# Vision cross-attention of a two-layer decoder: three-term output products, a weight fold spread over the attention steps, and a mask built in the stage before

### What is the reference?

```python
q = (text_hidden @ Wq)   # 16 heads of 128
k = (vision_tokens @ Wk) # 8 heads, each used by two heads of q
v = (vision_tokens @ Wv)
scores = einsum('bhtd,bhsd->bhts', q, k) / sqrt(128)
scores = where(vision_mask, scores, -inf)
attn = nan_to_num(softmax(scores, axis=-1))
out = einsum('bhts,bhsd->bhtd', attn, v)   # heads joined
x = x + out @ Wo
```

### Which lines change?

Three things are changed. The vo products are now kept as a high and a low f32r part and the output product of a unit is twelve f32r products instead of four f32 ones; for this DVE makes a low part of the weighed values of every unit (`low_o`), ahead of `masked` in its list, and `maxima` moves behind `copy_pT`. The fold is made in pairs of heads: three pairs first, the other thirteen one in each of the steps 0 to 12, at the end of the body of each engine. The mask is made by DVE in four pieces in the steps 12 to 15 of stage 4. Because the arenas are laid out anew, some of the weights of stage 6 are loaded after the last fold, some after the last projection, and some in stage 6.

```diff
+                def make_mask(g):          # stage 4, DVE, at the head of steps 12 to 15
+                    nc.vector.tensor_copy(mask_f, bits).then_inc(mask_made, 1)
+                    nc.vector.tensor_reduce(any_on[:, of], mask_f, AX_X, ALU.max).then_inc(mask_made, 1)
+                    nc.vector.tensor_scalar(mask_f, mask_f, -1.0, BIG, ALU.add, ALU.mult).then_inc(mask_made, 1)
+                    nc.vector.tensor_tensor(mask[:, of, :], mask_f, any_on[:, of].unsqueeze(2).to_broadcast([P, QUAD, P]),
+                                            ALU.mult).then_inc(mask_made, 1)
...
-            fold_ops = [("vo", h) for h in range(H)] + [("qk", h) for h in range(H)]
+            FIRST = 3
+            order = [("qk", 0), ("qk", 1), ("qk", 2), ("vo", 0), ("qk", 3), ("vo", 1), ("qk", 4), ("vo", 2), ("qk", 5), ("vo", 3), ("qk", 6),
+                     ("vo", 4), ("qk", 7), ("vo", 5), ("vo", 6), ("vo", 7)]
...
             # PE
+                def fold(f):
+                    kind, pair = order[f]
+                    if f > FIRST:
+                        pe.wait_ge(fold_lo, f)
...
                 def project(p):
+                    if p < 16:
+                        pe.wait_ge(fold_lo, made_by["qk", h // 2])
...
                 def weigh(u):
-                    wait_past(pe, o_sb, u)
+                    wait_past(pe, o_low, u)
...
-                    for h in range(QUAD):
-                        m = nc.tensor.matmul(b_y[b // 2][:, b % 2 * D:b % 2 * D + D], oT[:, h, :], fold[:, QUAD * q + h, :],
-                                             start=(opens and h == 0), stop=(closes and h == QUAD - 1), skip_group_check=True)
+                    terms = [(o_hi, vo_hi, h) for h in range(QUAD)] + [(o_hi, vo_lo, h) for h in range(QUAD)] + [(o_lo, vo_hi, h) for h in range(QUAD)]
+                    for j, (part, wt, h) in enumerate(terms):
+                        if j == 2 * QUAD:
+                            pe.wait_ge(o_low, u + 1)
+                        m = nc.tensor.matmul(b_y[b // 2][:, b % 2 * D:b % 2 * D + D], part[:, h, :], wt[:, QUAD * q + h, :],
+                                             start=(opens and j == 0), stop=(closes and j == len(terms) - 1), skip_group_check=True)
...
                         project(i + 4)
                     if on(3):
                         project_y(i - 3)
+                    if FIRST + i < len(order):
+                        fold(FIRST + i)
...
             # ACT
                     if on(-4):
                         copy_proj(i + 4)
+                    if FIRST + i < len(order):
+                        high_fold(FIRST + i)
...
             # DVE
+                def low_o(u):
+                    dve.wait_ge(o_sb, u + 1)
+                    wait_past(dve, o_used, u)
+                    nc.vector.tensor_tensor(o_lo, bank_q[b_oT], f32(o_hi), ALU.subtract).then_inc(o_low, 1)
...
+                    if on(3):
+                        low_o(i - 3)
                     if on(0):
                         masked(i)
-                        maxima(i)
                     if on(2):
                         copy_pT(i - 2)
+                    if on(0):
+                        maxima(i)
+                    if FIRST + i < len(order):
+                        low_fold(FIRST + i)
...
             # SP
+                sync.wait_ge(folded, len(order))
                 load_weights(sync, 6)
...
+                sync.wait_ge(pj, UNITS)
+                load_weights(sync, 7)
```

More of the change, by code:

```diff
@@ L160, in build_decoder @@
                   (o4_bias, A["o4_bias"]), (decay4, A["decay4"])]
-        c5 = carver(arena[0])
+        FOLD5_AT = 3208
+        FQ_LOW_AT = FOLD5_AT + 2 * H * D
+        c5 = carver(arena[1])
+        c5(FOLD5_AT)
         wqT5 = c5(H * D, "p (h k) -> p h k", h=H)
+        wo5 = c5(H * D, "p (h n) -> p h n", h=H)
+        kept_at = work.shape[1] - NB * ROW
+        c5 = carver(work[:, kept_at:])
+        mask_u8 = c5(NB * P // 4).bitcast(U8)
+        mask_f = c5(T4, "p (b t) -> p b t", b=QUAD)
         wkT5 = c5(KVH * CD, "p (h c) -> p h c", h=KVH)
         wvT5 = c5(KVH * CD, "p (h c) -> p h c", h=KVH)
-        wo5 = c5(H * D, "p (h n) -> p h n", h=H)
+        any_on = work[:, kept_at - 280 - 4 * 3 * QUAD - NB:kept_at - 280 - 4 * 3 * QUAD]
+        mask = arena[0][:, 10240 - NB * P // 2:10240].bitcast(BF16).rearrange("p (b t) -> p b t", b=NB)
         loads5 = [(wqT5, A["wqT5"].rearrange("(h p) k -> p h k", p=P)), (wkT5, A["wkT5"].rearrange("(h p) c -> p h c", p=P)),
@@ L172, in build_decoder @@
         wd6 = c6(EB * D, "p (e n) -> p e n", e=EB)
-        loads6 = []
+        UNDER_FQ, UNDER_O = 4, 5
+        loads6, loads6_late, loads6_last = [], [], []
         for m, name in enumerate(("wg", "wu")):
-            loads6 += [(wgu6[:, 0:E, :, m, :], A[f"L1_ffn_{name}"].rearrange("e (k p) i -> p e k i", p=P)),
+            src = A[f"L1_ffn_{name}"].rearrange("e (k p) i -> p e k i", p=P)
+            loads6 += [(wgu6[:, UNDER_O:E, :, m, :], src[:, UNDER_O:E]),
                        (wgu6[:, E:EB, :, m, :], A[f"{name}_s"].rearrange("e (k p) i -> p e k i", p=P))]
-        loads6 += [(wd6[:, 0:E, :], A["L1_ffn_wd"].rearrange("e p n -> p e n")),
-                   (wd6[:, E:EB, :], A["L1_ffn_wd_s"].rearrange("(e p) n -> p e n", p=P))]
-        loads = [None, loads1, loads2, loads3, loads4, loads5, loads6, []]
+            loads6_late += [(wgu6[:, 0:UNDER_FQ, :, m, :], src[:, 0:UNDER_FQ])]
+            loads6_last += [(wgu6[:, UNDER_FQ:UNDER_O, :, m, :], src[:, UNDER_FQ:UNDER_O])]
+        loads6_late += [(wd6[:, E:EB, :], A["L1_ffn_wd_s"].rearrange("(e p) n -> p e n", p=P)),
+                        (wd6[:, 0:E, :], A["L1_ffn_wd"].rearrange("e p n -> p e n"))]
+        loads = [None, loads1, loads2, loads3, loads4, loads5, loads6, loads6_late, loads6_last]
         router_in = top.enter_context(nc.semaphore("router_in"))
@@ L183, in build_decoder @@
         y_rows = nc.dram_tensor("y_rows", ((2 * NB + TILES) * P, D), F32).ap()
-        kept_at = work.shape[1] - NB * ROW
         h_kept_rows = work[:, kept_at:kept_at + NB * ROW].rearrange("p (b d) -> p b d", b=NB)
@@ L205, in build_decoder @@
         counts_ps = b_route[:, logit_at + 2 * GE:logit_at + 2 * GE + E]
-        w_in = [None] + [top.enter_context(nc.semaphore(f"w{s}_in")) for s in range(1, 7)]
+        w_in = [None] + [top.enter_context(nc.semaphore(f"w{name}_in")) for name in (1, 2, 3, 4, 5, 6, "6_late", "6_last")]
         def load_weights(sync, s):
-            if s > stages:
+            if min(s, 6) > stages:
                 return
@@ L1537, in stage4 @@
             setup, x_bias = sem("setup"), sem("x_bias")
+            mask_in, mask_made = sem("mask_in"), sem("mask_made")
             block = blocks.enter_context(nc.Block())
@@ L1550, in _ @@
                 load_weights(sync, 5)
+                sync.dma_start(mask_u8, A["mask"]).then_inc(mask_in, 16)
                 pad_rows(sync, 6, E + 1)
@@ L1665, in copy_v @@
                                             v4_bias.rearrange("p (h e) -> p h e", h=H), ALU.add).then_inc(v_sb, 1)
+                def make_mask(g):
+                    of = slice(QUAD * g, QUAD * g + QUAD)
+                    bits = mask_u8.rearrange("p (b t) -> p b t", b=NB)[:, of, :]
+                    dve.wait_ge(mask_in, 16)
+                    wait_past(dve, mask_made, 4 * g)
+                    nc.vector.tensor_copy(mask_f, bits).then_inc(mask_made, 1)
+                    dve.wait_ge(mask_made, 4 * g + 1)
+                    nc.vector.tensor_reduce(any_on[:, of], mask_f, AX_X, ALU.max).then_inc(mask_made, 1)
+                    dve.wait_ge(mask_made, 4 * g + 2)
+                    nc.vector.tensor_scalar(mask_f, mask_f, -1.0, BIG, ALU.add, ALU.mult).then_inc(mask_made, 1)
+                    dve.wait_ge(mask_made, 4 * g + 3)
+                    nc.vector.tensor_tensor(mask[:, of, :], mask_f, any_on[:, of].unsqueeze(2).to_broadcast([P, QUAD, P]),
+                                            ALU.mult).then_inc(mask_made, 1)
                 dve.wait_ge(setup, 4)
                 def body(i, on):
+                    if NB - NG <= i < NB:
+                        make_mask(i - NB + NG)
                     if on[0]:
@@ L1795, in stage5 @@
             w = carver(work)
[L1796 to L1799, removed]
+            vo_parts = nc.alloc_sbuf_tensor_at("fold_vo_parts", [P, 2 * H * D], F32R, offset=work_at)
+            vo_hi, vo_lo = (vo_parts[:, at:at + H * D].rearrange("p (h n) -> p h n", h=H) for at in (0, H * D))
+            fq_hi = nc.alloc_sbuf_tensor_at("fold_qk_high", [P, NQK], F32R, offset=work_at + 8 * H * D)[:, :].rearrange("p (k h c) -> p k h c", k=KD, h=H)
+            fq_lo = [nc.alloc_sbuf_tensor_at(f"fold_qk_low{k}", [P, H * CD], F32R, offset=even_at + 4 * at)[:, :].rearrange("p (h c) -> p h c", h=H)
+                     for k, at in enumerate((0, FQ_LOW_AT))]
```

(108 more changed lines are left out.)

### Where does the old version spend its time?

One profiled execution on the slowest core, in us unless ns is written; L12 is line 12 of the kernel. 1 busy time (PEld: TensorE's weight loads), 2 busy tenths in 40 slices (PEclk: granted clock), 3 DMA queues, 4 the chain that ended last, 5 costly groups with the idle time before them and its releaser, 6 DMA issues. The chain is left out here.

```text
span 1482.2 us, 28139 instructions
## 1 busy us (share of the span) xinstructions
PE 1341.5 (91%) x7986; PEld 1060.8 (72%) x7986; DVE 1051.1 (71%) x3488; ACT 796.5 (54%) x2289; POOL 624.1 (42%) x624
## 2 busy tenths in 40 slices
PE   5887899999999999799889998799999999988992
PEld 2565677777777777578767776678888888866882
DVE  4887688888888888658678887544546555566564
ACT  3344566666666666566367776455545545431230
POOL 4442566666666666244434344011221323223352
PEclk9999999999999999899989999899999999999996
DMA  7002000000000000190099100430000100002456
GB/s 265 16 0 89 3 7 7 4 5 6 4 4 5 5 4 6 59 319 15 7 349 322 48 1 2 139 95 0 15 1 1 37 9 11 19 11 77 114 160 213
DMA packets 57619, 90.82 MB, mean 61 GB/s; under 512 B 5408, under 2 KB 52000, under 8 KB 56096
## 3 DMA queue, kind: packets, MB, share of 16 engines
q1 hardware_dynamic: 53680, 79.06, 16.9%
q0 software_dynamic: 3840, 10.56, 1.9%
HBM read 76.95 MB, written 46.86 MB: 84 GB/s over the span
## 5 line engine op out<-in xcount | busy, mean ns | idle before, releaser
L2131 POOL TENSOR_TENSOR arena_odd<-arena_odd,work 128x512 f32<-128x512 f32 x64 | 66.5, 1038 | 235.9 <-DVE work L2064 235.8
L1986 ACT ACTIVATE arena_odd<-arena_odd,work 128x128 f32<-128x128 f32 x256 | 99.6, 390 | 118.1 <-DVE work L2055 118.1
L1027 ACT ACTIVATE work<-bank,work 128x128 f32<-128x128 f32 x256 | 113.8, 454 | 58.0 <-DVE work L1117 58.0
L1077 DVE CUSTOM_DVE_ANT_0 work<-work 128x128 f32<-128x128 f32 x512 | 127.6, 303 | 13.6 <-ACT work L1015 5.7
L1923 PE MATMUL bank<-work,arena_odd 128*128 128x256 f32 x512 | 121.2, 379 | 1.4 <-ACT arena_odd L1993 1.4
L929 PEld LDWEIGHTS bank<-ident,work 128*128 128x128 f32 x768 | 88.4, 141 | 43.1 <-issue 43.0
L929 PE MATMUL bank<-ident,work 128*128 128x128 f32 x768 | 106.5, 275 | 4.8 <-POOL work L1214 3.2
L2049 DVE TENSOR_TENSOR arena_odd<-bank,arena_odd 128x512 f32<-128x512 f32 x64 | 44.3, 691 | 93.5 <-PE bank L1899 93.4
L1923 PEld LDWEIGHTS bank<-work,arena_odd 128*128 128x128 f32 x512 | 96.3, 189 | 17.4 <-ACT arena_odd L1993 2.7
L1890 PE MATMUL bank<-h_parts,fold_qk_parts 128*128 128x512 f32 x384 | 103.9, 407 | 4.1 <-DVE h_parts L2034 4.1
L1614 POOL TENSOR_TENSOR work<-work 128x512 f32<-128x512 f32 x64 | 67.8, 1081 | 91.5 <-DVE work L1649 91.5
(11 more groups left out here) (296 smaller groups left out, 3810.7 us busy)
## 6 DMA issues: line engine op xcount, KB each, us to landing
h_rows<-in_pad_rows SPq DMA_DIRECT2D x16, 2080.0 KB, 32.4
work<-h_rows SPq DMA_DIRECT2D x48, 130.0 KB, 2.4
x_resid<-in_x SPq DMA_DIRECT2D x4, 512.0 KB, 5.4
arena_even<-in_L_xattn_Wq SPq DMA_DIRECT2D x1, 2048.0 KB, 7.7
arena_even<-in_L_xattn_Wo SPq DMA_DIRECT2D x1, 2048.0 KB, 16.3
arena_odd<-in_L_ffn_w_gate_up SPq DMA_DIRECT2D x1, 2048.0 KB, 8.6
arena_odd<-in_wqT SPq DMA_DIRECT2D x1, 2048.0 KB, 8.8
arena_odd<-in_L_xattn_Wo SPq DMA_DIRECT2D x1, 2048.0 KB, 11.3
```

Of the source, the lines that this page charges most:

```text
L1027: a = nc.scalar.activation(prob[:, q % 2, h, :], bank[b_S][:, h * P:h * P + P], ACT.Exp, bias=nmx[:, g:g + 1], scale=rq[:, g:g + 1], accum ...
L1077: t = nc.vector.tensor_tensor_reduce(junk[:, h, :], v, v, 1.0, 0.0, ALU.mult, ALU.add, ssq[:, QUAD * q + h:QUAD * q + h + 1])
L1986: a = nc.scalar.activation(prob[:, u % 4, h, :], prob[:, u % 4, h, :], ACT.Exp, bias=nmx[:, u % 4, h:h + 1], accum_out=z[:, u % 4, h:h + 1])
```

### How long did it take before?

| what | value |
|---|---|
| median of 3 runs | 1484.36 us (1481.18 to 1484.39) |
| profiled execution, its own time / span | 1483.98 / 1482.2 us |
| PE, DVE, ACT, POOL busy, share of the span | 91%, 71%, 54%, 42% |
| stage 5, 1000 to 1100 us of the span: PE, DVE, ACT, POOL busy | 99.61, 49.42, 51.56, 21.81 us, granted clock 1.00 |
| DVE busy in the five slices of 37 us from 741 to 926 us (stage 4) | 7, 8, 8, 8, 7 tenths |
| start of stage 5, 942 to 961.5 us: PE, DVE, ACT busy | 16.00, 12.92, 13.63 us, granted clock 0.91 |
| mask operations on DVE at the start of stage 5 (L2020, L2024, L2026, L2038) | 1.23, 2.29, 1.23, 2.28 us |
| output products, L1923: 512 instructions | 121.2 us busy |

### What was predicted before the run?

PE bounds stage 5 before; afterwards a loop of ACT and DVE was to hold the period near 5.3 us. Sum: 1484 - 15.5 + 17 + 2 + 5 = about 1493 us, 8 times in 10 between 1476 and 1507 us.

### What happened to the run time?

New time over old: 1.0109, so slower.

The changed kernel takes 1499.29 us (median of 4 runs, 1498.45 to 1499.54) against 1483.31 us before (median of 4 runs, one more than in the table ahead): ratio 1.0109, 95% interval 1.0097 to 1.0121. It is slower by 16 us. The profiled execution took 1499.19 us, its span is 1497.4 us.

What follows compares the result with a forecast made beforehand.

Steps and rivals of the forecast that it cites:

- The first projection can start 15.5 us earlier: Front of stage 5: with the fold moved out, the first projection starts near 946 instead of 961.5 us, 15.5 us less.
- The fold comes back inside a loop of ACT and DVE, 6.5 us a step and 17 us in all: First steps of stage 5: thirteen pairs add copy, low part and inverse, making steps about 6.5 us, some 17 us more.
- The plain step stays at about 5.3 us, since `low_o` ties ACT's copy to ACT's exponentials by way of DVE: Stage 5: the loop from copy through `low_o`, maxima and exponentials to the next copy takes about 5.3 us; PE idles.
- DVE's norm and routing steps may add 2 us: Stage 5: steps with DVE's norm and routing work may add 2 us in all.
- PE alone could repeat every 4.9 us, 26 us less in all: Stage 5: twelve f32r products take about 1.28 instead of 1.71 us; PE alone would save 26 us, not expected to arrive.
- The mask shows with 5 of its 7 us, because DVE is 7 to 8 tenths busy in stage 4: Stage 4: the mask's 7.0 us on DVE, formerly hidden behind PE's fold, now show with 5 us.
- The moved weight loads add nothing: Weight loads placed elsewhere by the change: they have tens of microseconds of slack and add nothing.
- The way in which the kernel would have been faster, 1473 us by a step of 4.9 us: Stage 5: more overlap closes the loop in 4.9 us, PE stays the bound, 51 steps return 20 us; faster, chance 0.2.

### Why the time rose, and where the forecast held

The main cause of the rise is the mask. Made in four pieces at the head of four DVE steps of the causal attention, it lengthened these steps from 44.3 to 56.8 us, 12.5 us; with the mask made at the start of the vision attention instead, and all else kept, the steps had their old length again (44.3 us) and the kernel took 1490.06 instead of 1499.29 us; it got back 9.2 of the 12.5 us, because the first masked scores then waited 3.6 us for the mask. That kernel was still 7.9 us slower than the one before. The two parts that were meant to pay bring almost nothing: the front is 15.7 us shorter and the first 13 steps are 14.3 us longer, and the fifty steps behind them stay where they were (272.6 before, 273.1 after) with three terms in place of the f32 products. With 3.6 us more at the end this is the sum: 12.5 - 15.7 + 14.3 + 0.5 + 3.6 = 15.2 us by the spans.

The forecast was 1493 us, the measured time 1499 us. That they are so near is in part luck: the mask cost 7.5 us more than forecast and the end of the kernel 3.6 us for which there was no term, while the fold and the plain steps came out some 4 us cheaper. Point by point:

- *The first projection can start 15.5 us earlier.* Right: the way from the end of stage 4 to the first masked scores is 15.7 us shorter. Of this some 2 us are the granted clock, 1.00 in this execution; in the two runs with `low_o` moved or left out, where the first fold products ran at the lower clock, it was 13.6 us.
- *The fold comes back inside a loop of ACT and DVE, 6.5 us a step and 17 us in all.* Right in kind, too large: 6.16 to 6.22 us, and the first 13 steps are 14.3 us longer. With the whole fold put in front again they were 10.9 us shorter, which is the fold's own share, and the kernel took 1500.85 us, about the same as with it spread.
- *The plain step stays at about 5.3 us, since `low_o` ties ACT's copy to ACT's exponentials by way of DVE.* Right: 5.22 us, and the starts of the items of the loop, from one copy to the next, add up to it. With `low_o` moved behind the maxima the step fell to 5.13 us with no work removed.
- *DVE's norm and routing steps may add 2 us.* The plain steps gained 0.09 us each, 4.5 us over fifty, and the steps with more work for DVE and the last ones lost 5.0 us, so 0.5 us is left.
- *PE alone could repeat every 4.9 us, 26 us less in all.* Wrong in size. I took the twelve products of 256 columns at half the spacing of one with 512, 0.107 us. They come every 0.133 us and together take 1.54 us against 1.73 for the four f32 ones; where PE runs without a wait, its step is 5.01 us. The gain that the loop hid was 0.3 us a step and not 0.4, and moving `low_o` out of the loop gave back only 5.6 us.
- *The mask shows with 5 of its 7 us, because DVE is 7 to 8 tenths busy in stage 4.* This is the term that was mis-sized: it cost 12.5 us. Three things were left out. The mask in quarters is more work than the mask whole: without a neighbour on POOL a piece took 2.42 to 2.46 us, where a quarter of 7.0 us is 1.76. Beside POOL's scaling, where the pieces stood, the cast of a quarter took 1.26 us, as long as the whole had taken before (1.23 us); with the mask at the start of stage 5, where POOL has nothing to do, it took 0.42 us. So a piece cost 3.08 us, 12.3 us in all. And DVE's share of busy time said nothing on the place: at the head of a step PE waits for what DVE does next, and stood still 2.57 or 2.58 us for each piece. In the first of the four steps the granted clock then fell to 0.50 for about 2 us, which cost some 1.5 us more than in the second; the fourth also had a stretch at 0.58 and grew by 3.84 us.
- The Trainium skill, SBUF — State Buffer, section "Who interferes with whom", says that a cast can take a pair of ports that DVE shares with GpSimd, and that the one that comes second then waits for the whole instruction of the other. The trace agrees: in the second of the four steps the cast starts at 895.47 us while POOL's two scalings run from 894.36 to 896.45 us, and it ends at 896.73 us, 0.28 us behind them.
- *The moved weight loads add nothing.* No wait for them was found. But stage 6 takes 3.0 us longer: a group of products that waits as long as before (3.2 us) then runs at a lower granted clock (0.55), 6.64 instead of 3.72 us. I had no term for that.
- The way in which the kernel would have been faster, 1473 us by a step of 4.9 us, did not come: where PE ran without a wait it took 5.01 us, and the loop took 5.22.

What stays open is the slow group in stage 6. It was there in three traces with the three terms and `low_o` ahead of `masked` (6.64, 5.30 and 6.47 us), in which PE was busy 94.6 to 96.0 of 100 us in the three stretches from 1000 to 1300 us. It was not there in the kernel before, with `low_o` moved, or with the f32 products, in which PE was busy 97.5 to 99.6 of 100 us. That goes together in six traces; no run isolates it.

### What carries over to other kernels?

Before work is moved to an engine with idle time, ask what waits for that engine at the very spot: four pieces of 3.1 us made the kernel 12.5 us longer here, in a stage where DVE was busy 7 to 8 tenths of the time. When a step gets an operation that one engine makes from another's copy, go round both lists and add up the starts: if the second engine's next item needs the first's, the sum is a period of its own, and it took away two thirds of what PE's shorter products offered (0.09 us a step came, of 0.30). Work taken from a prologue into such a loop cost there most of what it saved in front: 10.9 of 13.1 us.

### What did the runs show of the hardware?

- Products of type f32r with 128 rows of weights, each with its own load, came every 0.21 us at 512 columns but every 0.133 us at 256 columns, not 0.107: half as many columns was not half the time. Three f32r terms of 256 columns thus took 0.89 of one f32 product (1.54 to 1.73 us). The Trainium skill, TensorE: Matmul & The Clock Gate, section "Back-to-back issue gap", says that in a stream of loads and products the spacing is set by both; these rows are compatible with that rule, but no run here tells the share of the loads from that of the products.
- A cast from uint8 to f32 of 128x512 on DVE took 0.42 to 0.43 us with POOL idle and 1.26 us beside a POOL operation. The normalization of 128x256 just before it (a tensor_scalar) took 0.41 us with POOL idle and 1.12 us beside the same operation.
- After pauses of equal length PE was granted different clocks: 0.74 and then 0.50 behind the first pause of 2.57 us in stage 4, but 1.00 in the whole of the next step (895 to 909 us), with a pause of 2.58 us.
- Three pairs of the fold took 2.92 us in the changed kernel and 5.14 us in the same place with `low_o` moved, at the lower clock; stage 4 began and ended 2.2 us earlier in that run, and the first masked scores came at the same time in both (966.00 and 965.90 us).
